# Two score passes in the causal attention stage, and the feed-forward down product one slot later

**Profile.** One profiled execution on the slowest core, in us unless ns is written; L12 is line 12 of the kernel. 1 busy time (PEld: TensorE's weight loads), 2 busy tenths in 40 slices (PEclk: granted clock), 3 DMA queues, 4 the chain that ended last, 5 costly groups with the idle time before them and its releaser, 6 DMA issues. The chain is left out here.

```text
span 4062.6 us, 97872 instructions
## 1 busy us (share of the span) xinstructions
PE 3628.4 (89%) x29218; PEld 2386.0 (59%) x29218; DVE 3235.7 (80%) x9034; ACT 2181.8 (54%) x4615; POOL 919.5 (23%) x955
## 2 busy tenths in 40 slices
PE   4888888888988799999599999999999998899998
PEld 2455555555555566666366666666666666566666
DVE  7788888888887687876488878888888887777786
ACT  3566665665665333333376666666666665333333
POOL 3333333333331112221111111111111110121211
PEclk8999999999999899999799999999999999899999
DMA  4445344435333111111533333333223331111111
GB/s 95 83 93 101 74 90 100 81 77 109 80 75 66 37 44 41 44 41 39 145 70 69 71 67 71 59 59 64 59 59 71 70 63 36 32 46 42 43 44 36
DMA packets 268227, 268.89 MB, mean 66 GB/s; under 512 B 23760, under 2 KB 257104, under 8 KB 267856
## 3 DMA queue, kind: packets, MB, share of 16 engines
q1 hardware_dynamic: 257616, 247.62, 28.3%
q10 hardware_dynamic: 10240, 16.79, 1.7%
HBM read 163.65 MB, written 83.89 MB: 61 GB/s over the span
## 5 line engine op out<-in xcount | busy, mean ns | idle before, releaser
L597 DVE CUSTOM_DVE_ANT_0 b_biased<-b_s_ps,b_table 128x512 f32<-128x512 f32 x1024 | 692.4, 684 | 193.9 <-PE b_s_ps L851 179.7
L745 ACT ACTIVATE b_probs<-b_t_ps 128x512 f32<-128x512 f32 x1024 | 610.3, 596 | 428.0 <-PE b_t_ps L861 428.0
L861 PE MATMUL b_t_ps<-b_flip,b_shifted 128*128 128x128 f32 x4096 | 635.7, 279 | 0.7 <-DVE b_shifted L608 0.4
L861 PEld LDWEIGHTS b_t_ps<-b_flip,b_shifted 128*128 128x128 f32 x4096 | 528.6, 144 | 119.1 <-DVE b_shifted L608 18.6
L745 ACT ACTIVATE a_probs<-a_t_ps 128x128 f32<-128x128 f32 (+3 forms) x1024 | 441.4, 436 | 259.0 <-PE a_t_ps L861 238.8
L597 DVE CUSTOM_DVE_ANT_0 a_biased<-a_s_ps,a_table 128x128 f32<-128x128 f32 (+3 forms) x1024 | 487.3, 485 | 101.5 <-PE a_s_ps L851 45.2
L861 PE MATMUL a_t_ps<-ident,a_shifted 128*128 128x128 f32 x2560 | 471.0, 283 | 99.2 <-DVE a_shifted L608 93.1
L851 PE MATMUL b_s_ps<-b_k_stack,b_q_stack 96*128 96x512 bf16 x1024 | 406.0, 397 | 75.8 <-issue 50.6
L1355 PE MATMUL f_down<-wd_t,f_h_t 128*128 128x256 f32 x1536 | 368.9, 390 | 88.6 <-ACT f_h_t L1292 88.6
L608 DVE TENSOR_SCALAR b_shifted<-b_biased,b_top 128x512 f32<-128x512 f32 x768 | 433.3, 564 | 0.0
L861 PEld LDWEIGHTS a_t_ps<-ident,a_shifted 128*128 128x128 f32 x2560 | 297.3, 142 | 220.4 <-DVE a_shifted L608 119.7
(11 more groups left out here) (162 smaller groups left out, 5627.8 us busy)
## 6 DMA issues: line engine op xcount, KB each, us to landing
qk_parts<-a_parts SPq DMA_DIRECT2D x64, 384.0 KB, 2.6
a_q_stack<-qk_parts SPq DMA_DIRECT2D x192, 128.0 KB, 4.3
a_k_stack<-qk_parts SPq DMA_DIRECT2D x192, 128.0 KB, 4.3
qk_parts<-b_parts SPq DMA_DIRECT2D x64, 384.0 KB, 2.5
b_q_stack<-qk_parts SPq DMA_DIRECT2D x192, 128.0 KB, 4.1
b_k_stack<-qk_parts SPq DMA_DIRECT2D x192, 128.0 KB, 4.6
a_swapped<-a_plain ACTq DMA_DIRECT2D x128, 128.0 KB, 2.3
a_x_in<-in_x SPq DMA_DIRECT2D x16, 512.0 KB, 4.7
```

Source lines behind the costliest of these rows:

```text
L597: dve.tensor_tensor_reduce(out=biased[:, n % RING, 0:keys], in0=s_ps[n % RING][:, 0:keys], in1=table[:, 0 if rotary else head, first:first ...
L745: act.activation(probs[:, u % 2, m % G, 0:keys // P, :], t_ps[m % 2][:, 0:keys].rearrange("p (k q) -> p k q", q=P), ACT.Exp, scale=-1.0 if ...
L861: ins = pe.transpose(t_ps[m % 2][:, k * P:(k + 1) * P], shifted[:, m % RING, k * P:(k + 1) * P], (ident if rotary else flip)[:, :])
```

**Timings so far.**

| what | before |
|---|---|
| median of 3 runs | 4077.24 us |
| the profiled execution, its own time | 4064.41 us |
| its span in the trace | 4062.6 us |
| mean granted TensorE clock, share of full | 0.964 |
| busy in the span: PE, DVE, ACT, POOL | 3628.4, 3235.7, 2181.8, 919.5 us |
| first and last score step of stage a on VectorE | 62.8 us, 1300.0 us |
| loads of `q_stack` and `k_stack`, each 128 KB, issue to landing | 4.3 us |

**Computes.**

```python
x = x + attn_a(layernorm(x))      # 16 heads of 16, rotary, causal
x = x + ffn(layernorm(x))
x = x + attn_b(layernorm(x))      # 16 heads of 16, position bias, not causal
x = x + ffn(layernorm(x))

def attn_a(x):
    xn = layernorm(x) * gamma + beta
    q, k, v = rope(heads(xn @ Wq + bq)), rope(heads(xn @ Wk + bk)), heads(xn @ Wv + bv)
    scores = (q @ k.T) / sqrt(16)
    scores = scores * mask + (1 - mask) * -1e9       # mask = tril
    return x + (softmax(scores) @ v) @ Wo + bo       # softmax subtracts each row's maximum

def ffn(x):
    # fp4 = quantise and dequantise in blocks of 16 with the block's largest magnitude
    h = silu(fp4(x) @ fp4(w_gate).T) * (fp4(x) @ fp4(w_up).T)
    return fp4(h) @ fp4(w_down).T
```

**Change tried.** Attention a gets a function of its own, `causal_attention`; attention b keeps the old one. It works on a group of 4 heads in 16 slots, so 64 slots for a row.

- First pass: scores with queries on the partitions, as before; the mask is added by a second small matmul into the same bank (identity times a table of 128 x 128), and VectorE takes only the row maxima. Three banks.
- The maxima of a group are split into three BF16 parts, turned by TensorE, negated by ScalarE and written by DMA as three more rows under the stacked q; the stacked k has ones there.
- Second pass, 28 slots after the first: scores with keys on the partitions, less the maxima. Three banks. ScalarE takes the exponential of up to 512 columns at a time, GpSimd zeroes the upper triangle of the diagonal tiles, and TensorE multiplies by the values for up to 512 queries at a time. Nothing of the probabilities is transposed.
- The products for q and k, and all else through misc, have their own places in the 64 slots; the q product plus bias times the cosine is now one VectorE instruction that reads PSUM, where GpSimd did it from SBUF. The stacks are loaded by group of heads (24 loads of 64 KB each for a group).
- For the first row all four of the q and k products and both value products are done ahead of the first score; the tail after the last row has 59 slots, where it had 26 steps.
- Feed-forward: the down product moves from the slot of its transposes (t - 3) to the next one (t - 4), into the place between gate/up halves; the transposes of h go to the place behind the second half, and ScalarE copies them out after its second silu.

```diff
+FIRST_PASS = (tuple((3, (j,)) for j in range(G)) + tuple((2, (j,)) for j in range(G))
+              + ((1, (0, 1)), (1, (2, 3)), (0, (0, 1)), (0, (2, 3))))
+SECOND_PASS = FIRST_PASS[0:10] + ((0, (0, 1, 2, 3)),)
+FIRST_AT = (0, 1, 3, 4, 6, 7, 8, 10, 11, 12, 14, 15)
+SECOND_AT = (0, 1, 3, 4, 6, 7, 8, 10, 11, 12, 14)
+TOP_AT = 16
+TOP_TURN_AT = 18
+SECOND_LAG = 28
+MASK_AT = (34, 40, 42, 44)
+WEIGH_AT = (42, 42, 46, 46)
...
+def causal_attention(nc, name, x_src, x_dst, scratch, ident, w, vecs, tables, ffn_weights):
...
+            def score(b, g, i):
...
+                for e, j in enumerate(heads):
+                    pe.matmul(out[:, e * keys:(e + 1) * keys], q_stack[g][0:KROWS, j, c * P:(c + 1) * P],
+                              k_stack[g][0:KROWS, j, 0:keys], start=True, stop=False)
+                    ins = pe.matmul(out[:, (e + 1) * keys - P:(e + 1) * keys], ident_bf[:, :], later_bf[:, :],
+                                    start=False, stop=True)
+                ins.then_inc(scored, 1)
...
+            def row_max(b, g, i):
...
+                dve.tensor_reduce(out=top[:, g % 2, c, heads[0]:heads[-1] + 1],
+                                  in_=first_ps[n % FIRST_RING][:, 0:len(heads) * keys]
+                                  .rearrange("p (j k) -> p j k", k=keys), op=ALU.max, axis=AX.X).then_inc(maxed, 1)
...
+            def store_top(b, g):
+
+                act.wait_ge(top_copied, at(b, NG, g + 1))
+                act.sem_inc(dma_gate, 1)
+                for j in range(G):
+                    act.dma_start(q_stack[g % NG][KROWS:TOP_ROWS, j, :], top_rows[NPART * j:NPART * (j + 1), :])\
+                        .then_inc(top_stored, 16)
...
+            def score_again(b, g, i):
...
+                for e, j in enumerate(heads):
+                    ins = pe.matmul(second_ps[second_bank(n)][:, e * queries:(e + 1) * queries],
+                                    k_stack[g % NG][:, j, k * P:(k + 1) * P], q_stack[g % NG][:, j, k * P:L],
+                                    start=True, stop=True)
+                ins.then_inc(rescored, 1)
...
+            def weigh(b, g, k, more):
...
+                for j in range(G):
+                    ins = pe.matmul(o_ps[VW * j:VW * (j + 1), k * P:L], values[:, k, g % NG * G + j, :],
+                                    probs[k][:, j, :], start=(k == 0), stop=(k == NT - 1), tile_position=(0, VW * j))
+                ins.then_inc(pv_done, 1)
...
             def slot(t, c, i):
                 if tile_in(t):
                     gate_up(t, c, 0)
-                if tile_in(t - 3):
-                    turn_h(t - 3, 1 - c)
+                if tile_in(t - 4):
+                    down(t - 4)
                 if tile_in(t):
                     gate_up(t, c, 1)
                 if tile_in(t - 3):
-                    down(t - 3)
+                    turn_h(t - 3, 1 - c)
                 if pair_in(i + 1):
                     turn_z(i + 1, c)
```

More of the change, by code:

```diff
@@ L41 @@
 K_PARTS = (0, 1, 0, 1, 2, 0)
-SLOTS = len(Q_PARTS)
-KROWS = SLOTS * DH
-LOADS = 16 * 2 * SLOTS
+STACKED = len(Q_PARTS)
+KROWS = STACKED * DH
+LOADS = 16 * 2 * STACKED
 RING = 4
@@ L974, in _ @@
             bodies(pe, body)
+TILE_SLOTS = 16
+SLOTS = TILE_SLOTS * (H // G)
+FIRST_PASS = (tuple((3, (j,)) for j in range(G)) + tuple((2, (j,)) for j in range(G))
[3 more added lines that the diff above has]
+SECOND_AT = (0, 1, 3, 4, 6, 7, 8, 10, 11, 12, 14)
+FIRST_RING, SECOND_RING = 3, 3
+NF, NS = len(FIRST_PASS), len(SECOND_PASS)
+TOP_AT = 16
+TOP_TURN_AT = 18
@@ new lines @@
+SECOND_LAG = 28
+MASK_AT = (34, 40, 42, 44)
+WEIGH_AT = (42, 42, 46, 46)
+O_COPY_AT, O_TURN_AT, UNIT_AT = 47, 51, 52
+STATS_AT, APPLY_AT, SCALE_AT = (5, 11), (10, 16), (9, 15)
+USES = (("item", 2, 65), ("turn", None, 3), ("item", 3, 71), ("turn", None, 19), ("z", 0, 21), ("z", 1, 24),
+        ("item", 0, 27), ("item", 1, 31), ("turn", None, 35), ("heads", 0, 39), ("heads", 1, 43), ("out", 0, 47),
+        ("turn", None, 51), ("out", 1, 55), ("v", 0, 58), ("v", 1, 61))
+USE_AT = {(kind, n): s for kind, n, s in USES if kind != "turn"}
@@ L1041, in run @@
         def run(eng, slot):
-            for t in range(4):
+            for t in range(6):
                 slot(t, t % 2, t // 2)
-            with eng.Fori(2, pairs - 3) as i:
+            with eng.Fori(3, pairs - 3) as i:
                 for c in range(2):
                     slot(2 * i + c, c, i)
-            for t in range(2 * (pairs - 3), NTOK + 3):
+            for t in range(2 * (pairs - 3), NTOK + 4):
                 slot(t, t % 2, t // 2)
@@ L1079, in slot @@
             def slot(t, c, i):
-                if tile_in(t - 3):
-                    sp.wait_ge(added, t - 2)
+                if tile_in(t - 4):
+                    sp.wait_ge(added, t - 3)
                     sp.sem_inc(dma_gate, 1)
-                    sp.dma_start(dst_tile[t - 3, :, :], x_out[:, 1 - c, :]).then_inc(stored[1 - c], 16)
-                    if tile_in(t - 1):
-                        sp.dma_start(x_res[:, 1 - c, :], src_tile[t - 1, :, :]).then_inc(res_loaded[1 - c], 16)
+                    sp.dma_start(dst_tile[t - 4, :, :], x_out[:, c, :]).then_inc(stored[c], 16)
+                    if tile_in(t - 2):
+                        sp.dma_start(x_res[:, c, :], src_tile[t - 2, :, :]).then_inc(res_loaded[c], 16)
                 if c == 1 and pair_in(i + 3):
@@ L1242, in slot @@
                         h_round(i - 1)
-                    if tile_in(t - 3):
-                        add_down(t - 3, 1, i - 2)
+                    if tile_in(t - 4):
+                        add_down(t - 4, c, i - 2)
                     if pair_in(i + 2):
@@ L1254, in slot @@
                         h_magnitude(i)
-                    if tile_in(t - 3):
-                        add_down(t - 3, 0, i - 1)
+                    if tile_in(t - 4):
+                        add_down(t - 4, c, i - 2)
             run(dve, slot)
@@ L1307, in slot @@
                     z_apply(i + 2)
-                if tile_in(t - 3):
-                    h_copy(t - 3)
                 if tile_in(t):
@@ L1313, in slot @@
                     z_abs(i + 2)
+                if tile_in(t - 3):
+                    h_copy(t - 3)
                 if pair_in(i + 1):
@@ L1383, in build @@
         wd_t = ctx.enter_context(nc.sbuf_tensor("wd_t", [P, FT, D], FP32))
[L1384 to L1388, removed]
+        causal_attention(nc, "a", io["x"], x1, scratch, ident,
+                         {k: io["a_w" + k] for k in ("q", "k", "v", "o")},
+                         {k: io["a_" + k] for k in ("bq", "bk", "gamma", "beta")},
+                         {"bv": io["a_bv"], "bo": io["a_bo"], "cos": io["cos"], "sin": io["sin"]},
+                         ((io["w_gate"], io["w_up"], io["w_down"]), wgu_t, wd_t))
         feed_forward(nc, "f1", x1, x2, ident, wgu_t, wd_t)
```

637 lines of the change are left out of this document (added).

**Predicted.** It took TensorE and VectorE together to hold stage a, and TensorE alone after the change. 4077 less 175 (stage a, net of head and drain) less 55 (feed-forward) gave 3847, rounded to 3845 us; 3760 to 3930 us in 8 of 10.

**Outcome.** Slower: a run takes 4.6% more time than it did.

The changed kernel takes 4262.89 us (4260.26 to 4265.11), the kernel before 4076.86 us on the same chip: a ratio of 1.046, interval 1.0442 to 1.0478. The profiled execution took 4261.85 us with a span of 4260.1 us and a mean granted TensorE clock of 0.909, where it was 0.964.

The account below looks back on a forecast made before the run.

Parts of the forecast that it names:

- at 92% TensorE busy a row takes 63 to 64 us: Stage a: a row falls from 77.3 us to 63 to 64 us, 215 us less over 16 rows.
- 58 us of work a row: Stage a: TensorE, less transposes, plus second scores and mask products, is left with about 935 us, 58 us a row.
- with VectorE freed TensorE would run: Stage a: VectorE loses the shift (403.5 us), takes plain maxima, and at 52 us a row is no longer a bound.
- The strongest way to the other side: Stage a: dearer products and a stalling maxima chain keep rows at 77 us, time near 4100 us; slower: 0.04.
- Head and drain: Stage a's ends: q and k products first and 28 slots of lag give back about 40 us.
- forecast 55 us faster: Both feed-forwards: 7% of two times 600 us, less a slot each and waits for VectorE, net 55 us.
- a slot's delay: Feed-forward: delaying the down product a slot removes TensorE's only idle time, 28.0 us in 400 waiting for ScalarE's copy.

**Why the prediction was wrong.**

It forecast 3845 us; the time was 4262.89 us. The main cause is shown: at two places of the new stage a an in-order queue holds back work that TensorE waits for. With ScalarE's four DMAs of each group issued from SyncE instead, the kernel took 4101.95 us, 161 us less; with GpSimd's two residual steps moved behind the add that the first of them waits for, 4163.66 us, 99 us less; with both 3994.26 us, 269 us less and 1.8% faster than the kernel before. The whole loss was 186 us.

**The step that failed is "at 92% TensorE busy a row takes 63 to 64 us".** The prediction left TensorE 58 us of work a row and took its share of busy time as 92%, which leaves about 5 us idle. The share was assumed, not read from the new order. In the changed kernel it came out at 75%: a row took 87.0 us, with 21.6 us idle and 65.4 us busy. The idle time was the larger part of the miss, 16 us a row, and the longer busy time the other, 7 us. VectorE and TensorE had bound each other before; the prediction took it that with VectorE freed TensorE would run. But a second pass on three PSUM banks lets TensorE get only three exponentials ahead, and ScalarE was away for 2.8 us in every group. Issuing a DMA counts as busy on no engine in the profile; that an issuer stands still must be read from its queue's rows. The kernel before had such rows as well, the copies with swapped pairs.

**The clock was left out of the sum.** The prediction used its costs as they stood in the kernel before, where the granted clock was 0.98 in stage a and 0.97 in attention b. In the changed stage a it was 0.81: at or near half speed (1.2 GHz) after stops of 1.7 to 3.0 us and full (2.4 GHz) where TensorE ran on. Of the 16.4 us a row that the two edits gave, 7.5 were the same products at a higher clock, 0.90. The Trainium skill (TensorE: Matmul & The Clock Gate, What's actually happening) says that the clock follows how busy TensorE has recently been; the trace agrees, 0.50 in the 8 us behind two stops and 1.00 in the 13 us after.

**The amount of TensorE's work was sized nearly right, in part by luck.** The 58 us a row came from 2560 transposes at 155 ns taken away, 2048 products at 160 and 107 ns added, and shorter value products. With both stops gone TensorE was busy 57.9 us a row, but at a clock of 0.90. An estimate from busy time times clock (65.4 x 0.81 and 57.9 x 0.90, 52 to 53 us at full speed) puts the same work at 53 to 54 us at 0.98, so the 58 was some 5 us too much. Leaving out the 1024 mask products, put at 107 ns each, took 55.7 us off TensorE's busy time, 54 ns each. It took only 24 us off the kernel's time, so the amount of work did not bind the changed kernel.

**The strongest way to the other side was half right.** It expected a row to stay at 77 us and the time to end near 4100 us, with 0.04 for slower, because the added products cost more (score products 307 ns, mask products over 200) and because the chain of maxima, split, turn, copy, DMA and second pass stalls TensorE. The price of the products was not it, as the mask products show. Part of the chain was. But its length was not what cost: the same chain stayed, with 28 slots for it, and only the queue that issued the DMAs changed. What stood behind the issue in ScalarE's order was the price. It also missed the second stop altogether: the residual step at slot 45 waits for an add at slot 55, which the slot numbers of the new kernel show without any trace.

**Head and drain** were put at 40 us and came to about 35: 21.8 us more before the first row, and about 13 us after the last one (18.6 us with the first feed-forward, of which some 5 are its own, as in the second).

**The feed-forward was forecast 55 us faster and was about 10 us slower.** The step that failed is that TensorE's only idle time, the down product's wait of 28.0 us in 400 for ScalarE's copy, could be taken away by a slot's delay. Delayed, the product waited for VectorE's add instead, 34.5 us in 400. From first to last store a feed-forward took 556.8 us for 561.8, so 5 us came off where some 40 were expected, and the slot by which each tile comes later took about 9. With the add moved earlier the product waited for ScalarE's copy again, 36.9 us, and the kernel took 4015.17 us, where it had taken 3994.26. Only when VectorE's statistics of the next tiles and GpSimd's small steps on them were moved ahead of longer work did both engines' waits fall: VectorE's for the normalised tiles from 84.5 to 43.5 us in 400, TensorE's from 36.9 to 8.3, and the kernel's time to 3942.52 us. So the loop through VectorE, GpSimd and ScalarE held the pace, and TensorE's stop was slack in it.

**What stays open.** With both edits in stage a a row takes 70.6 us, not 63 to 64, which is some 107 us over 16 rows. TensorE is still idle 12.7 us in it, about 70% of that in four waits for VectorE (the maxima, their split, the cosine product, the normalised heads), 15 to 22 us in 600 each; what they cost was not tried. Nor was it tried whether the mask products cost more once the stops are gone, which of the two moves in the feed-forward did it, or why the add moved early alone made it slower.

**What to carry to other kernels.**

When a change takes work from a bound, don't divide what is left by the old share of busy time: walk through the new order of each queue and ask, for every instruction that waits long or issues DMAs, what stands behind it and who waits for that. Put the issue of small DMAs on a queue that computes nothing, and put a step that waits for another engine's slot behind that slot.

If an engine's stop moves to a new releaser each time it is removed, it is probably slack. A sum of busy time and one wait does not find the engine that sets the pace: in the feed-forward TensorE's filled the window before the change (372.0 and 28.0 us of 400) and after it (365.5 and 34.5), though moving its stop gained next to nothing. Follow each engine's longest wait back through the engines that release it until the chain closes, move its steps ahead of work that can wait, and time that.

**What the runs showed of the hardware.**

- Issuing one DMA of three rows held ScalarE's queue for 0.68 us (256 of them, median 677 ns; four in a row 2.78 us), and SyncE's for 640 ns. The Trainium skill (DMA: Bandwidth & Descriptors, Issuing engines are not separate DMA queues) says that spreading DMAs over engines only saves the time that it takes to initiate them, and that it is "usually small relative to the DMA itself". Here taking that time off ScalarE's queue was worth 161 us, because it stood ahead of exponentials.
- Short stops were enough for half the clock: behind stops of 1.84 and 1.69 us within 5 us the granted clock was 0.50 for 8 us. At 0.50 eight products of the value projection took 3.78 us; at 1.00 they take 1.99.
- The records of a group say little of what it is worth: 1024 mask products, 227.8 us by the page, were 55.7 us of TensorE's busy time and 24 us of the kernel's, in a kernel full of stops.
